# The routed experts' second projection in three half-precision products, its weight weighed during attention and split in two dense blocks

## What was changed

The second projection becomes three half-precision products. `act_t` gets a high and a low part, `wdn` too. In a slot ScalarE copies the turned activation's high half and signals `a_high` for each of its two copies; VectorE's new `act_low` subtracts it for the low half and gives `a_out`. `act_low(j)` stands behind `rows_low(j+1)` on VectorE. The scale is undone in ScalarE's output copy (`rows_out`).

The weight is split in blocks 10 and 11, in 24 pieces (3 chunks x 8 experts), two per chunk of the block: SyncE loads a piece into one of two float32 buffers (`wdn_in`) when the piece two before it is split, ScalarE makes its high half (`down_high`), VectorE its low half (`down_low`).

Its largest magnitude is found during attention passes 0 to 7, one expert a pass (`load_piece` on SyncE, `weigh_piece` on VectorE, between `add_attended` and `normalise_out`). Passes 8 to 11 weigh the shared first weight in the same way, passes 12 and 13 the shared second one. The reductions of pass 15 and of block 0 go. All three maxima are turned by TensorE at the start of pass 15. The shared weights are split earlier: `shared_high` before ScalarE's `weights_out(0)` of pass 15, two `shared_low` before `z_low(0)` and two behind `z_low(1)`; the second weight's split right behind the last pass. `z_low(i, 0)` stands before `weigh_context` in every pass.

The core of the diff:

```diff
@@ SyncE @@
+            def load_piece(i, rows_from):
+                sp.wait_ge(weighed, i - WEIGH_FROM + 1)
+                settle(sp)
+                if rows_from == WEIGH_FROM:
+                    sp.dma_start(weigh_in[:, 0:2 * D].rearrange("p (c n) -> p c n", n=D),
+                                 wdn_t[0:2 * P, bass.ds(i, 1), :].rearrange("(c p) o n -> p c (o n)", p=P)).then_inc(piece_loaded, 16)
+                    sp.dma_start(weigh_in[0:F - 2 * P, 2 * D:PIECE], wdn_t[2 * P:F, bass.ds(i, 1), :].rearrange("p o n -> p (o n)")).then_inc(piece_loaded, 16)
...
             def body(i, behind, ahead, ahead3, rows_from=None):
                 fetch_values(i)
+                if rows_from is not None:
+                    load_piece(i, rows_from)
...
+            def stage_down(n):
+                f, e = PIECES[n]
+                f0, fn = F_CH[f]
+                if n >= 2:
+                    sp.wait_ge(wd_low, n - 1)
+                sp.dma_start(wdn_in[0:fn, n % 2, :], wdn_t[f0:f0 + fn, e, :]).then_inc(wd_staged[n % 2], 16)
...
-            sp.wait_ge(w_low16, 1 + 2 * E)
-            for f, (f0, fn) in enumerate(F_CH):
-                sp.dma_start(wdn[0:fn, f, :], wdn_t[f0:f0 + fn].rearrange("p e n -> p (e n)")).then_inc(wdn_loaded, 16)
+            sp.wait_ge(r_pos, 1)
+            stage_down(0)
+            stage_down(1)
             for i in range(converted, SHARED_FIRST):
+                for f in range(len(FS_CH)):
+                    for n in pieces_at((i - converted) * len(FS_CH) + f):
+                        if n + 2 < len(PIECES):
+                            stage_down(n + 2)
                 store_base(i, i % 2, i // 2, True)
@@ TensorE, close_expert @@
                 for f, (f0, fn) in enumerate(F_CH):
-                    last = mm(d_bank[:, :], act_t[0:fn, b, f * P:(f + 1) * P], wdn[0:fn, f, bass.ds(e * D, D)],
-                              f == 0, f == len(F_CH) - 1)
+                    for ap, wp in PARTS:
+                        last = mm(d_bank[:, :], act_t[0:fn, b, ap, f * P:(f + 1) * P], wdn[0:fn, f, bass.ds(e * (2 * D) + wp * D, D)],
+                                  f == 0 and (ap, wp) == PARTS[0], f == len(F_CH) - 1 and (ap, wp) == PARTS[-1])
@@ ScalarE @@
+            def down_high(n):
+                f, e = PIECES[n]
+                fn = F_CH[f][1]
+                act.wait_ge(wd_staged[n % 2], 16 * (n // 2 + 1))
+                nc.scalar.activation(wdn[0:fn, f, e * 2 * D:e * 2 * D + D], wdn_in[0:fn, n % 2, :], ACT.Copy, scale=wd_scale[0:fn, 2:3]).then_inc(wd_high, 1)
...
+            for i in range(CONVERT_FROM + E // 2, SHARED_FIRST):
+                gates(i, lambda f: [down_high(n) for n in pieces_at((i - CONVERT_FROM - E // 2) * len(FS_CH) + f)])
@@ VectorE, a pass @@
-                if isinstance(i, int) and i == NB - 1:
-                    dve.wait_ge(ws_loaded, 48)
-                    link(V.tensor_reduce(out=ws_scale[:, 0:1], in_=wsgu_in[:, :, :].rearrange("p c n -> p (c n)"), axis=X, op=ALU.max, apply_absolute_value=True))
...
                 if behind:
                     add_attended(i)
+                if weighs:
+                    weigh_piece(i, weighs)
                 if behind:
                     normalise_out(i)
...
                 if ahead:
                     values_out(i)
+                if behind:
+                    z_low(i, 0)
                 if ahead2:
                     weigh_context(i + 2)
                 if ahead:
                     spread_context()
-                if behind:
-                    z_low(i, 0)
@@ VectorE, blocks 10 and 11 and the slots @@
+            def down_low(n):
+                f, e = PIECES[n]
+                fn = F_CH[f][1]
+                dve.wait_ge(wd_high, n + 1)
+                V.scalar_tensor_tensor(out=wdn[0:fn, f, e * 2 * D + D:(e + 1) * 2 * D], in0=wdn_in[0:fn, n % 2, :], scalar=wd_scale[0:fn, 2:3],
+                                       in1=wdn[0:fn, f, e * 2 * D:e * 2 * D + D], op0=ALU.mult, op1=ALU.subtract).then_inc(wd_low, 1)
...
+            def act_low(j, b):
+                rest = F_CH[2][1]
+                dve.wait_ge(a_high, j * 2 + 2)
+                V.tensor_tensor(act_t[:, b, LO, 0:2 * P], psum_b[1][:, 0:2 * P], act_t[:, b, HI, 0:2 * P], ALU.subtract)
+                V.tensor_tensor(act_t[0:rest, b, LO, 2 * P:3 * P], psum_b[1][0:rest, 2 * P:3 * P], act_t[0:rest, b, HI, 2 * P:3 * P], ALU.subtract).then_inc(a_out, 1)
```

More of the change, by code:

```diff
@@ L396, in stat_no, with pieces_at @@
             return i * (2 * SUB) + (2 * SUB + s + 1 - SUB * missing)
+        PIECES = [(f, e) for f in range(len(F_CH)) for e in range(E)]
+        def pieces_at(step):
+            return range(step * 2, min(step * 2 + 2, len(PIECES)))
         wsdn_loaded = sem("wsdn_loaded")
-        ws_rep_ready, ws_rep_turned = sem("ws_rep_ready"), sem("ws_rep_turned")
+        rows_zeroed = sem("rows_zeroed")
+        piece_loaded, weighed = sem("piece_loaded"), sem("weighed")
+        reps_ready, reps_turned = sem("reps_ready"), sem("reps_turned")
         ws_scaled = sem("ws_scaled")
-        wsd_rep_ready, wsd_rep_turned = sem("wsd_rep_ready"), sem("wsd_rep_turned")
         wsd_scaled, wsd_high, wsd_low = sem("wsd_scaled"), sem("wsd_high"), sem("wsd_low")
@@ L607, in load_expert @@
                 sp.dma_start(wgu_in[:, e + 1], wgu_t[:, e, :].rearrange("(c p) n -> p c n", p=P)).then_inc(wgu_loaded, 16)
-            for e in range(E - 1):
+            sp.wait_ge(wsd_low, len(WSD_PIECES))
+            sp.wait_ge(ws_low, KC)
+            for e in range(E):
                 load_expert(e)
@@ L787, in body @@
             def body(i, behind, ahead):
+                if isinstance(i, int) and i == NB - 1:
+                    wait_drained(pe, "V0", i - 1)
+                    pe.wait_ge(reps_ready, 1)
+                    for g in range(3):
+                        last = nc.tensor.transpose(psum_b[0][:, g * P:(g + 1) * P], reps[:, g, :], ident[:, :])
+                    last.then_inc(reps_turned, 1)
                 if ahead:
@@ L1116, in body @@
                 weigh_heads(i, 1)
+                if isinstance(i, int) and i == NB - 1:
+                    act.wait_ge(ws_loaded, 48)
+                    act.wait_ge(ws_scaled, 1)
+                    shared_high(range(KC))
                 weights_out(0, i)
@@ L1152, in _, with down_weights_high @@
             body(NB - 1, True, False)
+            def down_weights_high():
+                act.wait_ge(wsdn_loaded, 32)
+                act.wait_ge(wsd_scaled, 1)
+                act.wait_ge(ws_low, KC)
+                for f0, fn, rows_ in WSD_PIECES:
+                    nc.scalar.activation(wsdn[0:rows_, HI, f0:f0 + fn, :], wsdn_in[0:rows_, f0:f0 + fn, :], ACT.Copy,
+                                         scale=wsd_scale[0:rows_, 2:3]).then_inc(wsd_high, 1)
             attended_out(NB)
+            down_weights_high()
             z_out(NB)
@@ L1237, in rows_out @@
                     act.wait_ge(y_stored[b], k * 16)
-                copy(y_sb[:, b, :], d_bank[:, :]).then_inc(d_out, 1)
+                nc.scalar.activation(y_sb[:, b, :], d_bank[:, :], ACT.Copy, scale=wd_scale[:, 5:6]).then_inc(d_out, 1)
             rows_high(0, 0)
@@ L1460, in body @@
                     split_attended(i)
+                if isinstance(i, int) and i == NB - 1:
+                    dve.wait_ge(reps_turned, 1)
+                    find_scale(ws_scale, psum_b[0][:, 0:P])
+                    dve.sem_inc(ws_scaled, 1)
                 if ahead:
@@ L1500, in body @@
                 if isinstance(i, int) and i == NB - 1:
-                    for kc in range(KC):
-                        shared_low(kc)
+                    shared_low(2)
+                    shared_low(3)
                 if behind:
@@ L1701, in _ @@
             shared_block(5, 1, 2, nothing)
-            for first, end, converts in ((CONVERT_FROM, CONVERT_FROM + E // 2, True), (CONVERT_FROM + E // 2, SHARED_FIRST, False)):
-                with dve.Fori(first // 2, end // 2) as k:
-                    for b in range(2):
-                        shared_block(k * 2 + b, b, k, lambda f: weights_low16(k * 2 + b, f) if converts and f < 4 else None)
+            with dve.Fori(CONVERT_FROM // 2, (CONVERT_FROM + E // 2) // 2) as k:
+                for b in range(2):
+                    shared_block(k * 2 + b, b, k, lambda f: weights_low16(k * 2 + b, f) if f < 4 else None)
+            def down_low(n):
[4 more added lines that the diff above has]
+                                       in1=wdn[0:fn, f, e * 2 * D:e * 2 * D + D], op0=ALU.mult, op1=ALU.subtract).then_inc(wd_low, 1)
+            for i in range(CONVERT_FROM + E // 2, SHARED_FIRST):
+                shared_block(i, i % 2, i // 2, lambda f: [down_low(n) for n in pieces_at((i - CONVERT_FROM - E // 2) * len(FS_CH) + f)])
             t_bank = psum_b[0]
```

182 lines of the change are left out of this document (103 added, 79 removed).

## What the kernel has to compute

```python
x = x + xattn(layernorm(x), ctx, ctx)           # q, k, v, output projection; softmax over 16 heads
z = layernorm(x)
scores = softmax(z @ gate_weight.T)             # 8 experts, the best 2 of a token kept
gu  = z @ gate_up_weights[e].T                  # per expert: 512 -> 2*352
act = silu(gu[:, :F]) * gu[:, F:]
y   = sum over the 2 experts of score * (act @ down_weights[e].T)      # second projection, 352 -> 512
s   = z @ shared_gate_up.T                      # shared expert: 512 -> 2*704
y  += (silu(s[:, :Fs]) * s[:, Fs:]) @ shared_down.T                    # 704 -> 512
out = x + y
```

## Where the time went without the edit

| what | us |
|---|---|
| median of 3 runs | 1625.52 |
| the profiled execution | 1629.1 |
| its span, first to last instruction | 1627.4 |
| TensorE busy in the span | 1463.7 (90%) |
| VectorE busy | 845.2 (52%) |
| ScalarE busy | 627.7 (39%) |
| GpSimd busy | 494.8 (30%) |
| mean granted TensorE clock | 0.955 of full speed |

### One profiled run, no edit

One profiled execution on the slowest core, in us unless ns is written; L12 is line 12 of the kernel. 1 busy time (PEld: TensorE's weight loads), 2 busy tenths in 40 slices (PEclk: granted clock), 3 DMA queues, 4 the chain that ended last, 5 costly groups with the idle time before them and its releaser, 6 DMA issues.

```text
span 1627.4 us, 32475 instructions
## 1 busy us (share of the span) xinstructions
PE 1463.7 (90%) x10173; PEld 1091.9 (67%) x10174; DVE 845.2 (52%) x1794; ACT 627.7 (39%) x1476; POOL 494.8 (30%) x606
## 2 busy tenths in 40 slices
PE   5489999899999997669999997999999999999776
PEld 4488888888888886545766774666666666666444
DVE  6477878878888887567525622111111111111555
ACT  4255555656665553432214511332333223322111
POOL 4244444433333343003663001111111111111654
PEclk9699999999999998779999998999999999999888
DMA  5446557767667667291452262222222222222897
GB/s 178 88 102 147 150 151 151 162 164 174 157 146 146 145 124 231 76 348 66 53 77 68 77 219 78 78 77 77 76 69 74 77 77 77 77 77 91 294 329 256
DMA packets 258010, 215.07 MB, mean 132 GB/s; under 512 B 182645, under 2 KB 190909, under 8 KB 257614
## 3 DMA queue, kind: packets, MB, share of 16 engines
q1 hardware_dynamic: 240040, 170.37, 38.3%
q0 software_dynamic: 12880, 35.47, 7.8%
q10 hardware_dynamic: 5046, 8.66, 1.6%
HBM read 120.26 MB, written 69.01 MB: 116 GB/s over the span
## 4 chain that ended last, share of the span: by engine, by line
PE 53%; DVE 19%; issue 10%; POOL 7%; DMA 4%; ACT 3%; SPq 2%; DVEq 1%; POOLq 0%; ACTq 0%
PE psum_a L657 25%; PE psum_b L657 24%; POOL spread L1832 4%; DVE sc L1371 3%; PE psum_b L965 2%; DMA wgu_in<-expert_rows,pos_ix 2%; SPq L456 2%; DVE at_raw L387 1%; PE psum_b L987 1%; POOL rstd L1789 1%; DVE k_scale L1325 1%; POOL var_eps L1788 1%; DVE k_parts L1314 1%; DVE d_m L1599 1%; DVE gate_act L1574 1%
## 5 line engine op out<-in xcount | busy, mean ns | idle before, releaser
L657 PE MATMUL psum_a<-wgu,zg_t 128*128 x1704 | 268.6, 315 | 1.7 <-DVE zg_t L1721 1.7
L1726 DVE SCALAR_TENSOR_TENSOR silu<-psum_a,w_scale,silu 128x352 f32<-128x352 f32 x71 | 41.4, 584 | 404.1 <-ACT silu L1225 404.1
L1832 POOL TENSOR_TENSOR spread<-pr,own 128x512 f32<-128x512 f32 x128 | 136.7, 1099 | 336.0 <-DVE pr L1386 323.7
L1906 POOL DMA_INDIRECT zg<-z_rows,gather_ix x71 | 67.2, 946 | 519.9 <-DVE gather_ix L1717 512.2
L657 PEld LDWEIGHTS psum_a<-wgu,zg_t 128*128 128x128 f16 x1704 | 167.6, 98 | 85.0 <-issue 2.4
L657 PE MATMUL psum_b<-wdn,act_t 128*128 (+1 forms) x426 | 194.8, 593 | 0.9 <-ACT act_t L1034 0.9
L657 PE MATMUL psum_a<-zt_in,wsgu 128*128 128x256 f16 x1536 | 175.2, 277 | 9.9 <-DVE wsgu L1415 5.9
L657 PE MATMUL psum_b<-wsdn,sh_t 128*128 128x512 f16 (+1 forms) x576 | 145.2, 407 | 34.3 <-DVE sh_t L1580 28.2
L657 PEld LDWEIGHTS psum_a<-zt_in,wsgu 128*128 128x128 f16 x1536 | 151.1, 99 | 36.4 <-issue 11.7
L657 PEld LDWEIGHTS psum_b<-wsdn,sh_t 128*128 128x128 f16 (+1 forms) x576 | 55.9, 102 | 117.9 <-DVE sh_t L1580 40.8
L657 PEld LDWEIGHTS psum_b<-wdn,act_t 128*128 128x128 f32 (+1 forms) x426 | 75.6, 191 | 69.0 <-issue 69.0
(11 more groups left out here) (229 smaller groups left out, 2410.0 us busy)
## 6 DMA issues: line engine op xcount, KB each, us to landing
expert_rows<-y_sb SPq DMA_DIRECT2D x71, 256.0 KB, 2.9
k_st<-k_parts SPq DMA_DIRECT2D x192, 64.0 KB, 2.1
q_st<-q_parts SPq DMA_DIRECT2D x192, 64.0 KB, 2.2
wgu_in<-in_wgu_t SPq DMA_DIRECT2D x8, 1408.0 KB, 15.8
x_sb<-in_x SPq DMA_DIRECT2D x16, 512.0 KB, 3.4
cx_in<-in_ctx_t SPq DMA_DIRECT2D x16, 512.0 KB, 5.2
x_res<-in_x SPq DMA_DIRECT2D x16, 512.0 KB, 5.2
value_rows<-heads SPq DMA_DIRECT2D x16, 512.0 KB, 4.2
```

The source lines that it names most:

```text
L657: return nc.tensor.matmul(o, l, r, start=start, stop=stop)
L1726: V.scalar_tensor_tensor(out=silu[:, b, :], in0=psum_a[:, (2 * b + 1) * BANK:(2 * b + 1) * BANK + F], scalar=w_scale[:, 3:4], in1=silu[:, ...
L1832: G.tensor_tensor(spread[:, u * UG:(u + 1) * UG, :].rearrange("p r (g t) -> p r g t", t=GT), pr[:, s, u * UG:(u + 1) * UG, :].unsqueeze(3) ...
L1906: pool.indirect_dma_start(out=zg[:, b, :], out_offset=None, in_=z_d[:, :], in_offset=bass.IndirectOffsetOnAxis(ap=gather_ix[:, b:b + 1], a ...
```

## On the chip

The kernel now needs 3.0% less time.

The changed kernel takes **1577.38 us** (median of 8 runs, 1575.46 to 1580.27), the kernel before 1625.71 on the same chip: a ratio of 0.970 with a 95% interval of 0.969 to 0.972. The forecast was 1581, in a range of 1560 to 1606. The profiled execution took 1577.16 us, span 1575.4; that of before (1629.1) lay above its median, so the table shows 51.9 us where the medians differ by 48.3.

What follows compares the result with a forecast made beforehand. TensorE was taken as the bound, apart from waits in a few dips. Terms: -45.6 + 0.5 + 28.1 - 12.7 - 7.3 - 8.3 = -45.3, giving 1580.2 against the median; forecast 1581 us, range 1560 to 1606.

Steps and rivals of the forecast that it cites:

- Blocks 10 and 11: Splitting the weight there adds 28.1 us (+16 to +36): block 10 +16.3, block 11 +11.8.
- The trip: In blocks 10 and 11, reloading each pair of pieces takes 4.5 us (3.9 to 5.2), against steps of 2.6 us.
- I held the store responsible for the second pair's late issue: In block 11 the second pair is issued behind block 10's store and block 12's load, at about 5.2 us.
- Expert slots: Second projection of each slot shortens by 0.57 to 0.64 us; 45.6 us saved in 71 slots, without a stall.
- The bare pass of 0.215 us a product: In the slots' second projection, 9 half-precision products of one pass each take 1.94 us instead of 2.58.
- everything else in the slot would stay at 0.77 us beside the products: In each expert slot, transposes fill the other 0.77 us; slots were to be 6.28 us apart.
- Rival (b): Expert slots gain half, through weight loads or the new handoff (1604 us), or nothing (1626 us); chance 0.10.
- Attention passes: In passes 1 to 13, moving z_low(0) ahead of the next context's maximum and copy saves 12.7 us.
- 2.04 to 1.06, 0.98 saved: In passes 1 to 13, routing's 2.04 us wait gives way to attend's 1.06 us wait, saving 0.98 us each.
- The weighing: In the passes, a maximum of about 1.75 us before normalise_out hides in VectorE's 1.61 us idle; z stays 0.7 ahead.
- Pass 15 and block 0: Dropping the shared weights' reductions and splitting earlier saves 7.3 us in pass 15 and 8.3 (6 to 9) in block 0.
- the 0.5 taken off for late input: Block 0's saving cut from 8.8 to 8.3 us, since block 2's input follows the eight expert loads closely.

Runs made afterwards that it cites:

- the second of the three kernels on these blocks: Changed kernel with the first pair of pieces issued two blocks earlier and block 10's store behind the second pair of block 11's pieces: 1575.64 us.
- the reordered pass: Changed kernel with VectorE's z_low(0) put back behind the next context's maximum and copy, as in the kernel before: 1598.49 us, 0.984 of before.

## Looking back

### Why the prediction came near, and where it missed

**Blocks 10 and 11** went as worked out: the first pair landed at 10.1 us into the block (9.7), VectorE was through it at 12.3 (12.0) and through the fifth pair at 30.7 (30.0), the low half of chunk 4 came at 31.7 (30.9), the last 24 products took 7.9 us (7.8), the block 39.61 (38.7). The trip was 4.3 to 5.1 us once the 1 MB load was through (4.5). The loads took 2.9 us for 256 KB and 2.5 for 192; the estimate from the Trainium skill, DMA: Bandwidth & Descriptors, section "Anatomy of one DMA — SWDGE (gpsimd) path", 2.6 us for 256 KB, is 0.3 short of that. One step was right by accident: in block 11 I held the store responsible for the second pair's late issue; the release of the first comes then anyhow (the second of the three kernels on these blocks).

**Expert slots** are the term that was mis-sized: -38.6 instead of -45.0. The bare pass of 0.215 us a product was right, and no slot waits for the low halves (only the bare one after the last slot does: 1.62 us instead of 0.88, forecast +0.5). The failing step was that everything else in the slot would stay at 0.77 us beside the products: the 34 turns of the loop, hidden before, cost 0.16 us each (5.4 together with the loop written out), and the slot without them is 6.29 instead of 6.28. Rival (b) had a smaller gain, but for the weight loads or the hand-off.

**Attention passes**: the step "2.04 to 1.06, 0.98 saved" measured 0.94 a pass (37.27 to 36.33, means of the passes at full clock), and attend's wait took the place that pass 14 showed. The term was too small because it priced the wait alone: in three passes of before the clock fell after it, 1.57 us each, 4.7 in all. The prediction had that cost for gaps in block 10 and left it out here. The weighing was hidden as said, with some 0.5 us to spare where I had said 0.7; its loads were 704 KB a pass, not 768.

**Pass 15 and block 0**: -7.5 against -7.3. Block 0 gave -10.1 against -8.3, outside its bounds of 6 to 9: I took the old 10.42 us for a projection that lasted 9.54, and the 0.5 taken off for late input fell outside, since block 1's input was there and block 2's wait (2.24 us) belongs to blocks 1 to 9. The other 0.4 is that the projection began that much earlier than I had it.

The misses of +6.4 (slots) and -4.2, -1.8 and -5.2 (passes, block 0, scatters' chance) partly cancel; what is left, -1.8, lies mostly at the start. That the total came within 4 us of the forecast is therefore partly luck: four terms were off by 2 to 6 us each, and one of them (blocks 1 to 9) was no part of the forecast. The bounds given for the terms, added up, also make 1567 to 1596 and not 1566 to 1598.

### What to carry to other kernels

Price a staged load by its round trip against the time in which the next is wanted: the same pieces through the same two buffers cost 28.8 us at two a step and 3.9 at one. When products get shorter, look at what their length hid, the loop's turn on the instruction stream too; when a wait gets shorter, look in the windows whether the clock fell behind it, since that is gain beyond the wait. And before something is moved into a quiet stretch, look at which transfers already slow that stretch down.

### What was not expected of the hardware

GpSimd's scatters of single numbers, 0.02 MB in 65 us, make 512 KB stores land after 12.3 us instead of 2.9 and 256 KB loads after 9.8 instead of 2.8 (with and without them). The clock fell after three of 13 equal waits of 2.0 us, in the kernel before and again in the reordered pass, and after none of the changed kernel's 14 waits of 1.0 to 1.1 us. A turn of TensorE's loop costs 0.16 us between short products and nothing measurable between long ones. What in the scatters holds the other transfers, their many small packets or the writes to memory, stays open; it wasn't tried.
